# A four-layer graph network: layer-0 support sums placed among the edge counts, earlier table signals, packed bank needs, and a shared degree count

**Trace summary.** How to read it: one execution, slowest core, us unless ns; L and a number is a source line. 1 busy time by engine, 2 the same in 40 slices (tenths; PEclk the granted TensorE clock), 3 DMA queues, 4 the chain that set the end, 5 groups by cost and what they waited for, 6 DMA issues and landing times.

```text
span 1042.5 us, 17345 instructions
## 1 busy us (share of the span) xinstructions
PE 959.4 (92%) x4706; PEld 723.0 (69%) x4707; DVE 779.9 (75%) x1435; ACT 615.4 (59%) x969; POOL 407.5 (39%) x407
## 2 busy tenths in 40 slices
PE   6676997899899999999979999999989999998997
PEld 2333775567677777777766788888867777776886
DVE  4785955688889898889863696774348888898675
ACT  2366633788799888888814032334467777775410
POOL 1343101777777777777532222134000000062060
PEclk9776899899999999999989999999999999999999
DMA  7001433888988888888642000017853332204001
GB/s 282 2 2 74 202 132 94 260 275 265 292 273 276 261 253 258 266 259 253 191 183 102 1 1 1 1 64 296 265 142 77 85 82 62 62 1 162 2 31 50
DMA packets 62578, 152.11 MB, mean 146 GB/s; under 512 B 8240, under 2 KB 25392, under 8 KB 62256
## 3 DMA queue, kind: packets, MB, share of 16 engines
q1 hardware_dynamic: 41392, 82.08, 24.5%
q0 software_dynamic: 21120, 69.22, 21.5%
HBM read 130.30 MB, written 20.97 MB: 145 GB/s over the span
## 4 chain that ended last, share of the span: by engine, by line
PE 57%; POOL 19%; issue 9%; DVE 5%; ACT 4%; DMA 4%; SPq 1%; ACTq 0%; DVEq 0%; POOLq 0%
POOL arena L538 18%; PE ps L327 7%; PE ps L329 7%; PE ps L328 7%; PE ps L1115 6%; PE ps L1127 5%; PE ps L1148 5%; PE ps L1136 5%; PE ps L865 3%; DMA arena<-messages_dram,src_i 3%; PE ps L973 2%; PE ps L988 1%; PE ps L1226 1%; PE ps L1219 1%; DVE arena L1368 1%
## 5 line engine op out<-in xcount | busy, mean ns | idle before, releaser
L538 POOL DMA_INDIRECT arena<-messages_dram,src_i x264 | 254.7, 965 | 142.7 <-issue 140.5
L1503 DVE SCALAR_TENSOR_TENSOR msg_lo<-ps,msg_hi 128x1024 fp32r<-128x1024 f32 x132 | 161.4, 1222 | 10.8 <-ACT msg_hi L717 3.5
L708 ACT ACTIVATE ps<-arena 128x1024 f32<-128x1024 f32 x132 | 135.5, 1027 | 45.0 <-DMA arena<-messages_dram,src_i 32.5
L717 ACT ACTIVATE msg_hi<-ps 128x1024 fp32r<-128x1024 f32 x132 | 133.6, 1012 | 1.9 <-PE ps L973 1.8
L973 PE MATMUL ps<-w1e_hi,attr_hi 128*128 128x512 f32 x264 | 109.3, 414 | 21.6 <-ACT ps L708 19.1
L988 PE MATMUL ps<-msg_hi,oh_edge 128*128 128x512 f32 x264 | 105.0, 398 | 2.7 <-DVE msg_lo L1503 1.4
L973 PE MATMUL ps<-w1e_hi,attr_lo 128*128 128x512 f32 x264 | 104.4, 395 | 0.0
L973 PE MATMUL ps<-w1e_lo,attr_hi 128*128 128x512 f32 x264 | 104.1, 394 | 0.0
L988 PE MATMUL ps<-msg_lo,oh_edge 128*128 128x512 f32 x264 | 103.4, 392 | 0.0
L1620 DVE CUSTOM_DVE_ANT_0 arena<-ps,arena 128x1024 f32<-128x1024 f32 x64 | 78.1, 1221 | 25.1 <-PE ps L1127 18.7
L804 ACT ACTIVATE arena<-ps 128x512 f32<-128x512 f32 x128 | 69.5, 597 | 45.1 <-PE ps L1136 45.1
(11 more groups left out here) (303 smaller groups left out, 2008.8 us busy)
## 6 DMA issues: line engine op xcount, KB each, us to landing
arena<-in_attr_t_dram SPq DMA_DIRECT2D x132, 128.0 KB, 3.8
queries_keys_dram<-stage SPq DMA_DIRECT2D x16, 512.0 KB, 4.9
k_h<-queries_keys_dram SPq DMA_DIRECT2D x16, 512.0 KB, 7.0
arena<-messages_dram,src_i POOLq DMA_INDIRECT x264, 4.2
counts_dram<-arena SPq DMA_DIRECT2D x1, 4096.0 KB, 11.1
turned_counts_dram<-arena SPq DMA_DIRECT2D x8, 512.0 KB, 2.8
arena<-counts_dram SPq DMA_DIRECT2D x1, 4096.0 KB, 15.3
q_h<-queries_keys_dram SPq DMA_DIRECT2D x16, 256.0 KB, 5.1
```

Source lines behind the costliest of these rows:

```text
L538: pool.indirect_dma_start(out=gath[:, u, j * D:(j + 1) * D], out_offset=None, in_=p_dram, in_offset=bass.IndirectOffsetOnAxis(ap=src_i[:, ...
L708: act.activation(pair(u), gath[:, u % SLOTS, :], ACT.Copy).then_inc(seeded, 1)
L717: act.activation(msg_hi[:, u % PAIRS, :], pair(u), ACT.Relu).then_inc(hi_set, 1)
L1503: dve.scalar_tensor_tensor(msg_lo[:, u % PAIRS, :], pair(u), 0.0, msg_hi[:, u % PAIRS, :].bitcast(F32), ALU.max, ALU.subtract).then_inc(lo ...
```

**Old kernel.**

| quantity | value |
|---|---|
| time, median of 3 runs | 1042.64 us (1041.74 to 1043.2) |
| profiled execution, its time | 1044.15 us |
| profiled execution, its span | 1042.5 us |
| busy share of the span: PE, PEld, DVE, ACT, POOL | 92%, 69%, 75%, 59%, 39% |
| granted TensorE clock, mean over the span | 0.967 of full speed |
| stretch of the counts and degrees, 26 to 100 us: PE, DVE, ACT busy | 51.0, 55.0, 37.3 us of 74 us |

**Task.**

```python
support = x @ weight
adj = jnp.zeros((n, n)).at[edge_index[0], edge_index[1]].set(1.0)
adj = adj + jnp.eye(n)
degree = adj.sum(axis=1, keepdims=True)
d_inv_sqrt = jnp.where(degree > 0, jax.lax.rsqrt(degree), 0.0)
out = (d_inv_sqrt * adj * d_inv_sqrt.T) @ support + bias
x = _layernorm(x + out)
```

**Change tried.** Only one support sum, not four, runs ahead of the counts; the other seven run among them, one every 11 groups, and VectorE copies those seven out of PSUM (ScalarE copied the first four before, VectorE the last four). VectorE signals the count tables ready as soon as they are written, ahead of the chain of bank ends, and ScalarE waits for the bank ends by themselves. In the first round the engines run the body before they load the number of rounds. The needs of four groups are packed as bytes in one word, so that SyncE loads one word for four groups and shifts, where it loaded a word for each group, eight at a time. Of the degree chunks, the fourth (128 destinations) is summed by VectorE instead of ScalarE. After the degrees, the scaled supports are made ahead of the first copy of the turned counts, the second turned block uses two other banks, and VectorE's sums of turned counts are moved among its own split of the supports.

```diff
     BANKS = -(-N // WIDE)
-    CRING, ORING, FIRST, EVERY = 4, 8, 4, 16
+    CRING, ORING, FIRST, EVERY = 4, 8, 1, 11
     PASSES = N // SPAN
...
     AGAIN = 9
-    GATES = 8
     CHUNKS = (0, 256, 512, 768, 896, N)
+    LATE = len(CHUNKS) - 3
+    chunk = {(CHUNKS[q + 1] - 1) // WIDE: q for q in range(len(CHUNKS) - 1)}
     H = 8
...
         place_b = sb("place_b", [P, GROUPS], U8)
-        ready_i = sb("ready_i", [P, GROUPS], I32)
+        ready_b = sb("ready_b", [P, GROUPS], U8)
         end_f = sb("end_f", [P, 1], F32)
...
 
+        def turn_banks(i):
+
+            return ps[:, 6:8, :] if i == 1 else ps[:, 0:2, :]
+
         def agg_slot(last):
...
             eng.wait_ge(plan_set, 1)
+            body(0)
             n = eng.value_load(rounds_i[0:1, which:which + 1], min_val=1, max_val=most)
-            body(0)
             with eng.If(n > 1):
...
             sp.dma_start(w1h_s, w1h_t.rearrange("(k p) n -> p k n", p=P)).then_inc(s_w1h, 16)
+            ready_words = ready_b[:].bitcast(I32)
+
             def gate_round(r):
...
                 sp.sem_inc(spacer, 1)
-                for g in (0, *range(2, GROUPS, GATES)):
-                    needs = [sp.value_load(ready_i[0:1, n:n + 1], min_val=1, max_val=BANKS)
-                             for n in range(g, min(g + GATES if g else 2, GROUPS))]
-                    for ready in needs:
-                        sp.wait_ge(count_free, ready)
-                        sp.sem_inc(bank_ready, 1)
+                for g in range(GROUPS):
+                    if g % 4 == 0:
+                        packed = sp.value_load(ready_words[0:1, g // 4:g // 4 + 1])
+                    shifted = packed if g % 4 == 0 else packed >> (g % 4 * 8)
+                    ready = sp.snap(shifted & 0xFF, min_val=1, max_val=BANKS)
+                    sp.wait_ge(count_free, ready)
+                    sp.sem_inc(bank_ready, 1)
             rounds(sp, gate_round, 0, PASSES)
...
 
-            act.wait_ge(plan_set, 1)
-            chunk = {(CHUNKS[q + 1] - 1) // WIDE: q for q in range(len(CHUNKS) - 1)}
+            act.wait_ge(plan_in, 9)
             for b in range(BANKS):
...
                     act.activation(ps[:, b % CRING, :], zero_s[:, 0:1].broadcast_to([P, 512]), ACT.Copy).then_inc(count_free, 1)
-                if b in chunk:
+                if b in chunk and chunk[b] != LATE:
                     q = chunk[b]
                     act.wait_ge(tail_added, b)
-                    if q:
+                    if q > LATE:
+                        act.wait_ge(deg_v_set, NB)
+                    elif q:
                         act.wait_ge(deg_set, q * NB)
...
                 act.wait_ge(turn_mm, i + 1)
-                act.activation(adj_r[:, :, i * P:(i + 1) * P], ps[:, 0:2, :].rearrange("p a (c n) -> p (a c) n", n=P), ACT.Sign)\
+                act.activation(adj_r[:, :, i * P:(i + 1) * P], turn_banks(i).rearrange("p a (c n) -> p (a c) n", n=P), ACT.Sign)\
                    .then_inc(adj_set, 1)
...
                     act.wait_ge(indeg_set, i - 3)
-                act.activation(ct_out[:, i % 4, :], ps[:, 0:2, :].rearrange("p a n -> p (a n)"), ACT.Copy).then_inc(ct_set, 1)
+                act.activation(ct_out[:, i % 4, :], turn_banks(i).rearrange("p a n -> p (a n)"), ACT.Copy).then_inc(ct_set, 1)
             act.wait_ge(root_set, 1)
...
             near(0)
-            counts_out(0)
             act.wait_ge(dinv_set, 1)
...
                 act.activation(sup_hi[:, b, :], sup[:, b, :], ACT.Copy, scale=dinv[:, b:b + 1]).then_inc(sup_scaled, 1)
-            near(1)
+                if b == 1:
+                    counts_out(0)
+                if b == 3:
+                    near(1)
             counts_out(1)
...
                     pe.wait_ge(s_xt[i // 4], 16)
-                if i >= FIRST:
-                    pe.wait_ge(sup_out, i - 3)
+                if i == 4:
+                    pe.wait_ge(sup_out, FIRST)
                 for k in range(KD):
...
             supports(0)
-            supports(1)
-            supports(2)
             pe.wait_ge(plan_in, 8)
...
             pe.wait_ge(plan_in, 9)
-            supports(3)
 
...
             def turn_counts(i):
-                if i >= 1:
-                    pe.wait_ge(ct_set, i)
+                if i >= 2:
+                    pe.wait_ge(ct_set, i if i > 2 else 1)
                 for b in range(NB):
-                    mm = pe.transpose(ps[:, b // 4, (b % 4) * P:(b % 4 + 1) * P], cnt[:, i, b * P:(b + 1) * P], ident[:])
+                    mm = pe.transpose(turn_banks(i)[:, b // 4, (b % 4) * P:(b % 4 + 1) * P], cnt[:, i, b * P:(b + 1) * P], ident[:])
                 mm.then_inc(turn_mm, 1)
...
                 link(dve.tensor_copy(b0_f, q0))
-                dve.tensor_scalar(ready_i[:], b0_f, 1.0, None, ALU.add)
+                dve.tensor_scalar(ready_b[:], b0_f, 1.0, None, ALU.add)
                 link(dve.scalar_tensor_tensor(b2_f, b0_f, float(SPAN), first_f, ALU.mult, ALU.add))
...
             count_tables(link)
+            dve.sem_inc(tables_set, 1)
+            dve.sem_inc(plan_set, 1)
             link(dve.tensor_scalar(b2_f, b0_f, part_f[:, 0:1], 0.0, ALU.is_le, ALU.add, accum_out=end_f[:]))
...
             dve.sem_inc(plan_in, 1)
-            dve.sem_inc(tables_set, 1)
-            dve.sem_inc(plan_set, 1)
 
...
             last = len(CHUNKS) - 2
+            whole = (CHUNKS[last] - 1) // WIDE
+            dve.wait_ge(main_out, whole + 1)
+            dve.wait_ge(tail_added, whole)
+            dve.wait_ge(deg_set, LATE * NB)
+            for h in range(NB):
+                dve.tensor_scalar(junk[:, h, 0:CHUNKS[last] - CHUNKS[LATE]], cnt[:, h, CHUNKS[LATE]:CHUNKS[last]], 0.0, 0.0,
+                                  ALU.is_gt, ALU.add, accum_out=deg_q[:, h, LATE:last]).then_inc(deg_v_set, 1)
             dve.wait_ge(main_out, BANKS)
             dve.wait_ge(tail_added, BANKS - 1)
-            dve.wait_ge(deg_set, last * NB)
+            dve.wait_ge(deg_v_set, NB)
             for h in range(NB // 2, NB):
...
                                   accum_out=deg_q[:, h, last:last + 1]).then_inc(deg_v_set, 1)
-            dve.wait_ge(deg_v_set, NB // 2)
-            dve.wait_ge(deg_set, last * NB + NB // 2)
+            dve.wait_ge(deg_v_set, NB + NB // 2)
+            dve.wait_ge(deg_set, LATE * NB + NB // 2)
             dve.tensor_reduce(deg[:], deg_q[:, :, :], mybir.AxisListType.X, ALU.add).then_inc(deg_sum, 1)
 
-            def counts_turned(i):
+            def loops_in(i):
 
...
                 dve.tensor_tensor(diag, diag.bitcast(F32), ident[:], ALU.add).then_inc(diag_set, 1)
+
+            def counts_turned(i):
+
+                if i >= 2:
+                    loops_in(i)
                 dve.wait_ge(ct_set, i + 1)
...
             dve.reciprocal(dinv[:], root[:]).then_inc(dinv_set, 1)
-            counts_turned(0)
+            loops_in(0)
             dve.wait_ge(dinv_set, 1)
             for b in range(NB):
+                if b == 3:
+                    counts_turned(0)
+                if b == 5:
+                    loops_in(1)
                 dve.wait_ge(sup_scaled, b + 1)
```

**Outcome.** Faster: a run takes 1.3% less time than it did.

| | before | after |
|---|---|---|
| time, median of 4 runs | 1042.19 us (1040.77 to 1043.2) | 1029.3 us (1027.69 to 1029.98) |
| ratio, 95% interval | | 0.9865 [0.9853, 0.9877] |
| span of the profiled execution | 1042.5 us | 1028.2 us |
| granted clock, mean of the span | 0.967 | 0.975 |

The ratio is 14.1 us of 1042.2.

What follows compares the result with a forecast made beforehand. One chain through all engines bounds the first 100 us or so, VectorE's one-hot tiles pacing the counts. Counts ending about 8 us earlier and 2.3 us for the degree chunk: about 10 us off 1042.6, giving 1032.5 us, range 1028 to 1038.5.

Steps and rivals of the forecast that it cites:

- the place: Up to about 100 us one chain runs through all engines; a shift of its end should pass whole into layer 0.
- the two causes: Before and in the counts: three support sums no longer ahead, 8 us earlier; TensorE's 3.40 us stall mostly gone.
- Start of the counts: Ahead of the counts: hot tiles start near 19 us instead of 27.19, 8 us earlier.
- The stall behind SyncE: In the counts: TensorE's 3.40 us stall behind SyncE's batch of loads should mostly go, giving 3 to 4 us back.
- The price of the sums: Among the counts: three more sums of about 4.77 us, charged 1 to 2 us each with VectorE's copy, about 4 in all.
- The degree chunk: In front of the last three banks: moving the chunk off ScalarE, there from 94.54 to 96.89, saves 2.3 us more.
- Layer 0: At the layer-0 start: no net gain, as VectorE's work there only changes order.
- The way to a slower time: In the counts: all seven sums run at the lower clock and hold the counts up by their full length, about 1046 us.

**Why the prediction was right, and where its sizes were off.**

The prediction was 1032.5 us in a range of 1028 to 1038.5; the kernel took 1029.3. The direction, the place and the two causes were right: the counts start earlier because three support sums no longer stand in front of them, and TensorE no longer waits behind SyncE's loads as it did. The sum was too small, 10 us against 14 measured (ratio 0.9865), because one cause was read too small and the price of the added sums too large; the degree chunk, read too large, made up for a part of that.

**The main cause is a pair.** With only the support sums moved, the kernel before became about 6 us faster (ratio 0.9942, interval 0.9924 to 0.9961); with only the packed bank needs, about 5 us (0.9951, interval 0.9934 to 0.9967); together with the small parts, 14 us. Taken back out of the changed kernel, the packed needs cost about 9 us (ratio to before 0.9955 instead of 0.9865) and the placement about 7 us (0.9932). The traces of the counts say the same more sharply. From the first one-hot tile to the last count the packed needs take off 4.3 us where four sums run among the counts (67.4 to 63.1 us), and 7.2 us where seven do (71.0 to 63.8).

**Start of the counts: right.** The prediction put the first one-hot tile near 19 us instead of 27.2; it came at 18.0. With the sums back in front it came at 25.0.

**The stall behind SyncE: the mis-sized term.** The prediction took the 3.40 us that TensorE once waits behind SyncE's loads and gave the change 3 to 4 us. Before, TensorE began to count at 29.21 us and reached its sum behind 16 groups at 41.48 us; with packed needs and the sums back in front it went from 28.33 to 34.05 us, 6.6 us less. Of these, 4.2 us are waits behind SyncE: a second one, 1.39 us at 38.69 us, was left out of the prediction. Another 1.8 us are the count matmuls themselves: before, the granted clock was 0.50 to 0.54 from 34.3 us on, just behind the stall and with 12 of the 16 groups still to come; with the packed needs 12 of them were done at 1.00. With seven sums the loads cost still more: with the old loads in the changed kernel TensorE reached its first sum 3.8 us later, VectorE's ring was full by then, and VectorE idled 5.57 us of that sum instead of 3.21. SyncE's own waits are the sign: before, it waited only 9.7 us for ScalarE to clear banks, with the packed needs alone 37.0 us, after the whole change 35.6 us; an engine that releases others and waits for its own resource is early enough. That fewer words are loaded and that they are loaded one at a time were changed together, and no run parts the two.

**The price of the sums: too high for the changed kernel.** The prediction charged 1 to 2 us for each of three added sums, from 10.9 us that VectorE waited in seven waits. Three of those waits, 3.1 us, stand ahead of the first sum among the counts and belong to the stall behind SyncE; the four sums cost VectorE 7.8 us. With the old loads the price was as charged: with only the sums moved, the counts took 5.2 us longer (67.4 to 72.6 us), 1.7 us a sum, what the stall adds to it included. With the packed needs it was less: put back in front of the counts, the three shortened them by 2.2 us, 0.7 us each, little more than two traces of the same counts differ by (1.3 us); left out altogether, with the other sums 16 groups apart, they changed the time by nothing measurable (ratio 0.9871 against 0.9865), and VectorE idled no less behind four sums (7.6 us) than behind seven (6.8 us).

What the seven sums add to TensorE's work is mostly made up by its clock, as far as the traces show; no run holds the clock fixed. With four sums 16 groups apart each ran at a mean granted clock of 0.69 to 0.77 and took 4.8 to 5.3 us; with seven 11 groups apart, five took 3.65 us at 1.00. With the three left out, the clock over the counts was 0.76 against 0.90 and the four sums took 20.2 us in their windows, as much as before (20.2). The clock has two levels, 1.2 and 2.4 GHz, and a mean between them is a stretch that holds both: the first sum among the counts before began at the lower level (0.50 from 41.5 to 44 us) and ended at the upper one (1.00 from 45 us). Behind that sum the counts ran at 1.00 up to 51 us and at 0.55 from there to the next sum, which began at 0.50; in the changed kernel the counts ran at 1.00 throughout the 3.1 and 3.2 us in front of its last two sums, and so did these. The Trainium skill, TensorE: Matmul & The Clock Gate, section What's actually happening, puts it so: "the default state is throttled, and activity releases the throttle." By that rule the trace agrees: the sums bring the clock up, and the sparser counts behind them let it fall unless the next sum comes first.

**The degree chunk: too high.** The prediction gave 2.3 us for taking 128 destinations' degrees off ScalarE, since they stood in front of the last three banks. With the chunk put back the kernel took 1029.64 us, which the noise does not part from 1029.3. Counted from the start of the last support sum, the move does bring the last bank out 2.1 us earlier, but the start of layer 0's turned counts only 0.5 us. The other traces agree: the turned counts begin 4.1 to 4.2 us behind the last count in the four kernels with the chunk on VectorE, and with it on ScalarE 4.7 to 4.8 us behind it with seven sums among the counts and 5.9 to 6.0 us with four. So the term is some 0.6 us in the changed kernel and 1.8 us in the order of before. ScalarE waits 1.51 us for VectorE, which had been given the work, and TensorE is not ready: GpSimd's last addition ends at 84.29 us, and TensorE starts the turned counts at 86.02, behind a branch of its own that takes 3.45 us after the last count. The step that failed was to take a piece off one engine's chain without asking when the engines behind it would be ready.

**Layer 0: right in sum.** No net gain was expected from its order. From the reciprocal of the degrees to the first gather the two kernels take the same time: both ends moved by 15.3 us. No run undid this order alone.

**What stays open.** The two causes alone add up to about 11 us of 14, each with an interval of some 2 us either way. All the small parts together (the early table signal, the loads behind the first body, the degree chunk, layer 0's order) added about 2 us to the packed needs (ratio 0.9951 to 0.9932) and nothing to the moved sums (0.9942 to 0.9955), neither clear of the noise. The rest may be the two causes helping each other; the small parts but for the chunk were not run one by one. The first sum also began 0.57 us earlier in the changed kernel's trace than in the one of before, on the landing of x, which the change does not touch; in all the other traces it began as in the changed kernel's.

The way to a slower time that the prediction named, all seven sums at the lower clock, did not come about: two of the seven took over 5.6 us. Its price, about 1046 us, does not follow from its own terms either: three times 4.77 us against 8 us gained is over 6 us more than 1042.6, near 1049 us.

**What to carry to other kernels.**

When an engine only hands out permissions, read its own waits: here it seldom waited for the resource that it guards, it was late itself, and part of its cost stood under waits that bear other names. Work placed in gaps was close to free only while the ring that feeds the next engine still had room, so a stall in front of it was paid twice. A part moved from one engine to another in a chain is priced at the time the join waits for the later of both, and at what the next engine can start by then, not at its own length. Before two traces are compared at their ends, see whether they already differ ahead of the edit.

**What the runs showed of the hardware that was not expected.**

Seven dense support sums instead of four in the same stretch cost next to no time, with the granted clock kept up: 0.76 over 24 to 82 us with four sums, 0.90 with seven, and 3.65 us in most of the sums instead of about 5. With seven sums, the first and the third took 5.6 to 6.5 us and the second 3.65 us in the changed kernel, in the one with the needs put back and in the one with only the sums moved. That order is not fixed: with the degree chunk put back the first, second and fourth took about 5.4 us and the third 3.65.

TensorE's branch behind the counts took 3.3 to 3.9 us in every kernel here. Before, it was hidden behind the last banks' additions; in the changed kernel 1.7 us of it stood in the open.
